# A graph kernel's edge counting: two of eleven PSUM moves go from ScalarE to VectorE, and GpSimd adds the identity in four pieces

**Trace summary.** The page is one execution under the profiler, slowest core; times in us unless marked ns, Lnnn a source line. Parts: engine busy times, 40 slices in busy tenths (PEclk is TensorE's granted clock), DMA queues, the critical chain, the costliest instruction groups (busy, mean ns, idle before and its releaser), DMA issues. The chain is left out here.

```text
span 2438.6 us, 84869 instructions
## 1 busy us (share of the span) xinstructions
PE 1997.3 (82%) x34483; PEld 1812.1 (74%) x34483; DVE 1935.8 (79%) x3406; ACT 1699.0 (70%) x2519; POOL 156.9 (6%) x116
## 2 busy tenths in 40 slices
PE   5588885997997996788768999889998899969745
PEld 5455553996997996678758999689996899959723
DVE  7699994887986987423389999899998999966854
ACT  6599995666666764110079999799996999937622
POOL 3222220000000000000010000000000000002500
PEclk9799997998998998898989999999999999989968
DMA  4266666442442340646423332233322333125201
GB/s 123 96 257 272 273 272 242 137 122 80 123 133 83 116 132 24 202 135 209 129 89 99 98 105 84 61 95 105 98 78 67 93 100 105 31 92 166 81 0 27
DMA packets 179031, 294.75 MB, mean 121 GB/s; under 512 B 6022, under 2 KB 158778, under 8 KB 178750
## 3 DMA queue, kind: packets, MB, share of 16 engines
q1 hardware_dynamic: 178138, 289.07, 36.0%
q0 software_dynamic: 624, 1.66, 0.2%
HBM read 206.04 MB, written 84.47 MB: 119 GB/s over the span
## 5 line engine op out<-in xcount | busy, mean ns | idle before, releaser
L1377 ACT ACTIVATE relmsk<-relad,relthr 125x625 bf16 (+1 forms) x1080 | 770.8, 808 | 19.2 <-DVE relsel L1434 18.4
L1584 PE MATMUL ps<-relmv,relsel 125*128 125x66 f16 x15000 | 736.0, 197 | 32.4 <-DVE relsel L1434 30.5
L1584 PEld LDWEIGHTS ps<-relmv,relsel 125*128 125x128 f16 x15000 | 684.4, 100 | 53.5 <-DVE relsel L1434 30.8
L1588 PE MATMUL ps<-relmv,relct 125*128 125x132 f16 x3750 | 543.9, 229 | 0.0
L1434 DVE TENSOR_TENSOR relsel<-relmsk,relct 125x1920 f16<-125x1920 bf16 (+1 forms) x375 | 422.4, 1127 | 12.4 <-ACT relmsk L1377 12.4
L1429 DVE SCALAR_TENSOR_TENSOR relsel<-relad,relthr,relct 125x625 f16<-125x625 f16 (+1 forms) x420 | 357.9, 861 | 7.8 <-DVE relnum L1463 6.4
L1588 PEld LDWEIGHTS ps<-relmv,relct 125*128 125x128 f16 x3750 | 246.4, 99 | 0.0
L614 ACT ACTIVATE stage<-ps 125x900 f32 (+1 forms) x275 | 232.2, 959 | 6.9 <-PE ps L555 6.9
L555 PE MATMUL ps<-col_room,lo_room 125*128 125x150 bf16 x1575 | 143.2, 232 | 39.3 <-ACT stage L614 29.8
L555 PEld LDWEIGHTS ps<-col_room,lo_room 125*128 125x128 bf16 x1575 | 111.0, 98 | 79.0 <-ACT stage L614 60.7
L478 DVE TENSOR_TENSOR lo_room<-iota_pair,window_lo 125x1536 bf16<-125x1536 f16 x150 | 133.8, 892 | 39.6 <-PE ps L555 37.0
(11 more groups left out here) (495 smaller groups left out, 2756.8 us busy)
## 6 DMA issues: line engine op xcount, KB each, us to landing
counts<-stage SPq DMA_DIRECT2D x75, 800.0 KB, 4.8
ct<-counts_all SPq DMA_DIRECT2D x75, 800.0 KB, 4.7
relct<-counts SPq DMA_DIRECT2D x75, 800.0 KB, 4.9
counts_all<-total SPq DMA_DIRECT2D x25, 800.0 KB, 7.1
stage<-counts_all SPq DMA_DIRECT2D x25, 800.0 KB, 4.7
g1ct<-counts_all SPq DMA_DIRECT2D x25, 800.0 KB, 4.6
g2ct<-counts_all SPq DMA_DIRECT2D x25, 800.0 KB, 4.6
relad<-ad_rows SPq DMA_DIRECT2D x12, 1250.0 KB
```

The lines of the kernel that those rows point to most:

```text
L1377: act.activation(msk[:, s % 5, n, :, 0:P], ad[:, bass.ds(g % 2, 1), h] .rearrange("p a (b d) -> p (a b) d", d=PAD)[:, :, 0:P], ACT.Relu, b ...
L1584: pe.matmul(K.ps[:, b, 2 * h * F:2 * (h + 1) * F], sel[:, s % 5, h, b], vs[:, (h * 2 + p) * 2 * F:(h * 2 + p + 1) * 2 * F], start=False, s ...
L1588: ins = pe.matmul(K.ps[:, b, 0:2 * HF].rearrange("p (h a f) -> p h a f", h=H, a=2)[:, :, 1], ct[0:P, s // 5, b, s % 5], vs[:, (4 + p) * HF ...
```

**Starting point.**

| | before |
|---|---|
| median of 3 runs | 2441.91 us (2440.58 to 2442.36) |
| the profiled execution's own time | 2440.58 us |
| its span in the profile | 2438.6 us |
| TensorE busy over the span | 1997.3 us, 82% |
| VectorE busy over the span | 1935.8 us, 79% |
| ScalarE busy over the span | 1699.0 us, 70% |
| GpSimd busy over the span | 156.9 us, 6% |

**Computes.**

```python
edge_index = jnp.stack([src, dst])
x = _layernorm(x + _L0_gnn_ref(x, edge_index, ...))               # 3 single-head attention layers
x = _layernorm(x + _L1_gnn_ref(x, edge_index, ...))               # 2 graph convolutions
x = _layernorm(x + _L2_gnn_ref(x, ..., edge_index, edge_type_3))  # 4 heads, 3 kinds of edge
x = _layernorm(x + _L3_gnn_ref(x, ..., edge_index, ...))          # attention over keys, then a feed-forward net
# each layer is built on sums over edges, such as
z = jax.ops.segment_sum(alpha[:, None] * h[src], dst, num_segments=N) + b[l]
```

**Change tried.** In every pass VectorE moves units 4 and 10 from PSUM, and ScalarE the other nine; unit 4 is moved after VectorE's chunk 3, and unit 10 after chunk 0 of the next pass, with one more after the last pass. The sums come after units 0, 2, 5 and 8 on TensorE (before: 0, 3, 6, 9), and ScalarE moves them after its units 1, 3, 6 and 9. GpSimd adds the identity with four instructions of 125x125 elements where there were two, of 125x375 and 125x125. A semaphore `taken_v` counts VectorE's moves. The branch for wide inputs, left out here, gets the same two moves.

```diff
@@ -417,7 +417,13 @@
     CHUNK = 12
     CHUNKS = [(CHUNK * c, min(CHUNK * c + CHUNK, PITCH)) for c in range(6)]
 
-    SUMS = {0: (2, True), 3: (3, True), 6: (0, False), 9: (1, False)}
+    BY_DVE = (4, 10)
+    by_act = [n for n in range(UNITS) if n not in BY_DVE]
+    acts = lambda n: sum(i <= n for i in by_act)
+
+    SUMS = {0: (2, True), 2: (3, True), 5: (0, False), 8: (1, False)}
+
+    TOTALS = {1: (2, True), 3: (3, True), 6: (0, False), 9: (1, False)}
 
     with ExitStack() as ctx:
         sb = lambda name, shape, dt: ctx.enter_context(nc.sbuf_tensor(name, shape, dt))
...
@@ -457,16 +463,23 @@
 
                     pool.wait_ge(moved, 4 * i + 7)
 
-                    own = stage[0:P, bass.ds(i % STAGES, 1), :, bass.ds(i, 1), 0:P].rearrange("p a r h d -> p (a r h) d")
-                    pool.tensor_tensor(own, own, K.ident16[0:P, 0:P].unsqueeze(1).to_broadcast([P, R, P]), ALU.add
-                                       ).then_inc(diag, 1)
-                    own = total[0:P, bass.ds(i % 2, 1), bass.ds(i, 1), 0:P].rearrange("p a h d -> p (a h) d")
-                    pool.tensor_tensor(own, own, K.ident16[0:P, 0:P].unsqueeze(1), ALU.add).then_inc(diag, 1)
+                    for own in [stage[0:P, bass.ds(i % STAGES, 1), r, bass.ds(i, 1), 0:P] for r in range(R)] + \
+                            [total[0:P, bass.ds(i % 2, 1), bass.ds(i, 1), 0:P]]:
+                        own = own.rearrange("p a h d -> p (a h) d")
+                        pool.tensor_tensor(own, own, K.ident16[0:P, 0:P].unsqueeze(1), ALU.add).then_inc(diag, 1)
                 pool.wait_ge(Q.mx, 2)
                 pool.partition_all_reduce(Q.gmax[:, 1], Q.gmax[:, 0], P, bass.bass_isa.ReduceOp.max).then_inc(Q.mxr, 1)
 
             @block.vector
             def _(v):
+                def move(i, n, block):
+
+                    v.wait_ge(counted, UNITS * i + (n + 1 if block == 0 else 0) + (UNITS if block == 0 else UNITS))
+                    slot = bass.ds((i % STAGES) if block == 0 else ((i + STAGES - 1) % STAGES), 1)
+                    out, got = unit_move(slot, n)
+                    v.tensor_copy(out, got).then_inc(taken_v, 1)
+
+                v.sem_inc(taken_v, 1)
                 wide = v.value_load(K.wide[0:1, 0:1], min_val=0, max_val=1)
                 with v.If(wide < 1):
                     with v.Fori(0, NB) as i:
...
@@ -482,6 +495,13 @@
                             v.tensor_tensor(col1[:, p0:p1], K.iota_pair[:].unsqueeze(1).to_broadcast(shape),
                                             window_col[:, bass.ds(i * (PITCH // 2) + p0, p1 - p0)].unsqueeze(2)
                                             .to_broadcast(shape), ALU.is_equal).then_inc(hot, 1)
+                            if c == 0:
+
+                                move(i, 10, -1)
+                            if c == 3:
+
+                                v.wait_ge(stored, 64 * i + 64)
+                                move(i, 4, 0)
                 with v.Else():
                     def wide_bank(i, k):
...
@@ -518,9 +546,11 @@
 
                     done = i - 1 if before else i
                     if before:
-                        pe.wait_ge(taken_a, UNITS * i + (9 if c == 2 else UNITS))
+                        pe.wait_ge(taken_a, 9 * i + (acts(8) if c == 2 else 9))
+                        pe.wait_ge(taken_v, 2 * i + (1 if c == 2 else 2))
                     else:
-                        pe.wait_ge(taken_a, UNITS * i + UNITS + 3 * c + 3)
+                        pe.wait_ge(taken_a, 9 * i + 9 + acts(3 * c + 2))
+                        pe.wait_ge(taken_v, 2 * i + (2 if c == 0 else 3))
                     slot = (i + STAGES - 1) % STAGES if before else i % STAGES
 
                     pe.wait_ge(moved, 4 * i + n + 1)
...
@@ -537,7 +567,12 @@
                         before, body = n - 3, i
                     else:
                         before, body = {0: 9, 1: 10, 2: 8}[n], i - 1
-                    pe.wait_ge(taken_a, UNITS * i + (UNITS if n >= 3 else 0) + before + 1)
+                    if before == 4:
+                        pe.wait_ge(taken_v, 2 * i + 3)
+                    elif before == 10:
+                        pe.wait_ge(taken_v, 2 * i + 2)
+                    else:
+                        pe.wait_ge(taken_a, 9 * i + (9 if n >= 3 else 0) + acts(before))
 
                 def target(n, j, rows=P):
...
@@ -581,7 +616,8 @@
                             if n in SUMS:
                                 add_up(i, list(SUMS).index(n), *SUMS[n])
 
-                pe.wait_ge(taken_a, UNITS * NB + UNITS)
+                pe.wait_ge(taken_a, 9 * NB + 9)
+                pe.wait_ge(taken_v, 2 * NB + 2)
                 pe.sem_inc(still, 1)
                 add_up(NB, 0, 2, True)
                 add_up(NB, 1, 3, True)
...
@@ -595,7 +631,7 @@
 
             @block.scalar
             def _(act):
-                act.sem_inc(taken_a, UNITS)
+                act.sem_inc(taken_a, 9)
 
                 def move_total(i, n, c, before):
                     act.wait_ge(summed, 4 * i + n + 1)
...
@@ -609,11 +645,12 @@
                 with act.Fori(0, NB) as i:
                     act.wait_ge(stored, 64 * i + 64)
                     for n in range(UNITS):
-                        act.wait_ge(counted, UNITS * i + UNITS + n + 1)
-                        out, got = unit_move(bass.ds(i % STAGES, 1), n)
-                        act.activation(out, got, ACT.Copy).then_inc(taken_a, 1)
-                        if n in SUMS:
-                            move_total(i, list(SUMS).index(n), *SUMS[n])
+                        if n in by_act:
+                            act.wait_ge(counted, UNITS * i + UNITS + n + 1)
+                            out, got = unit_move(bass.ds(i % STAGES, 1), n)
+                            act.activation(out, got, ACT.Copy).then_inc(taken_a, 1)
+                        if n in TOTALS:
+                            move_total(i, list(TOTALS).index(n), *TOTALS[n])
                 move_total(NB, 0, 2, True)
                 move_total(NB, 1, 3, True)
                 Q.exp_of_sources(act)
...
@@ -630,7 +667,7 @@
             def _(sp):
                 sp.sem_inc(stored, 64 * STAGES)
                 with sp.Fori(0, NB) as i:
-                    sp.wait_ge(diag, 2 * i + 2)
+                    sp.wait_ge(diag, 4 * i + 4)
 
                     sp.wait_ge(stored, 64 * i + 64 * STAGES)
                     for r in range(R):
```

More of the change, by code:

```diff
@@ L430, in count_edges @@
         col_wide = K.col_room[:, 0:SLOTS * BANKW].rearrange("p (s c) -> p s c", c=BANKW)
-        (hot, counted, taken_a, summed, diag, wide_hot, wide_used, moved, still) = (
-            S("count_" + n) for n in ("hot", "counted", "takena", "summed", "diag",
+        (hot, counted, taken_a, taken_v, summed, diag, wide_hot, wide_used, moved, still) = (
+            S("count_" + n) for n in ("hot", "counted", "takena", "takenv", "summed", "diag",
                                       "wide_hot", "wide_used", "moved", "still"))
@@ L500, in _ @@
                     with v.Fori(0, NB) as i:
-                        with v.Fori(0, BANKS) as k:
+                        move(i, 10, -1)
+                        with v.Fori(0, 10) as k:
                             wide_bank(i, k)
+                        v.wait_ge(stored, 64 * i + 64)
+                        move(i, 4, 0)
+                        with v.Fori(10, BANKS) as k:
+                            wide_bank(i, k)
+                v.wait_ge(counted, UNITS * NB + UNITS)
+                out, got = unit_move(slice((NB + STAGES - 1) % STAGES, (NB + STAGES - 1) % STAGES + 1), 10)
+                v.tensor_copy(out, got).then_inc(taken_v, 1)
                 link = Chain(v, Q.own)
```

**After the run.** The kernel now needs 1.9% more time.

The changed kernel takes 2488.25 us (median of 4 runs, 2486.23 to 2488.94) against 2441.24 us of the kernel before (4 runs, 2439.15 to 2442.36): a ratio of 1.0188, with a 95% interval of 1.0176 to 1.0201. It is 47 us slower. The profiled execution's span went from 2438.6 to 2485.3 us. Each ratio here is an estimate over the single runs and not the quotient of the two medians, from which it can differ by about 0.1%.

The account below looks back on a forecast made before the run. VectorE was to become the bound: 11.11 + 1.5 = 12.6 us a pass, less 0.45 for hidden adds, 12.15 us against 12.09, +1.5 us over 25 passes, start and draining cancelling; about 2442 us, range 2431 to 2454.

Parts of the forecast that it names:

- the pace of a pass is the busiest engine's load: Counting stage, 25 passes of 12.09 us: ScalarE's moves set the pace before, VectorE becomes the bound after.
- ScalarE's load: Counting stage: ScalarE, busy 11.57 us a pass, gives up one full and one half move, leaving about 10 us.
- VectorE's load: Counting stage: VectorE's 11.11 us plus 1.5 us for the two copies makes 12.6 us a pass.
- The copies: VectorE's copies from PSUM: 1.08 us for 900 elements, 0.61 for 450, about 1.5 us together after overlap.
- GpSimd's adds beside a copy: Counting stage: two adds of 0.42 us fit beside VectorE's copy of unit 4, giving back some 0.45 us a pass.
- 3 us gained at the start of the stage cancel 3 us of draining: Counting stage's ends: VectorE starts some 3 us ahead of ScalarE; about 3 us of draining follows, which cancels.
- The strongest slower case: Counting stage: no add hides, or VectorE waits for TensorE before copies; 12.6 us a pass, 2454 us; slower overall 0.32.

**Why the prediction was wrong.**

**The forecast was about no change, 2442 us within 2431 to 2454, and the kernel took 2488.25 us against 2441.24 before, a ratio of 1.0188.** The main cause is a ring of waits between TensorE and ScalarE that the new order of the sums makes. In the new order each of the four sums of a pass is moved to SBUF one unit later than TensorE makes it. So ScalarE first waits for and moves one more unit, and TensorE may not start the next sum until the last one has left the shared PSUM banks. From the start of one sum to the start of the next these four links measured 3.78, 2.86, 3.77 and 3.84 us, together the pass of 14.26 us, where it had been 12.09. That order alone, put into the kernel before with all moves left on ScalarE, gave a pass of 14.27 us and 2479.78 us, a ratio of 1.0164 (1.0147 to 1.0181): 41 of the 47 us. The changed kernel with only the old order put back took 2438.47 us, ratio 1.0007 (0.9983 to 1.0031). With the new places of the sums on TensorE but each moved at once it took 2447.0 us, ratio 1.0025 (1.0015 to 1.0036). With the first sum alone moved at once, one link fell from 3.78 to 2.62 us, the pass to 13.18 us and the time to 2461.28 us, ratio 1.0085.

**The step that failed: the pace of a pass is the busiest engine's load.** The prediction took ScalarE's load down to about 10 us a pass, VectorE's up to 12.6, and named VectorE the bound. It added up loads, and never followed the order of waits through the part of the diff that moved the sums and their moves apart; it priced that part at nothing. In the changed kernel no engine was full: VectorE was busy 12.71 us of 14.26, ScalarE 10.79, TensorE 9.54. (ScalarE's load was put 0.8 us too low, which cost nothing here.) A steady pass longer than every engine's load is the sign to look for a loop of waits.

**VectorE's load was right.** The copies were estimated at 1.08 and 0.61 us from smaller copies and took 1.10 and 0.63 us; the load without anything hidden was forecast at 12.6 us a pass and was 12.71. The Trainium skill, page "VectorE: DVE Perf Modes", section on the TRN2 errata, gives a copy out of PSUM as 120 cycles and, without a faster mode, one per element at 0.96 GHz, which makes an estimate of 1.06 and 0.59 us; the trace is 0.03 us above it on both.

**GpSimd's adds beside a copy: right without the ring, missed with it.** The prediction let 0.45 us a pass of adds hide beside VectorE's copy of unit 4, which left 12.15 us a pass. In the changed kernel none did: the adds wait for a sum that ScalarE moves, and began 0.14 us past the copy's end. With the old order of the sums put back, VectorE was busy all of a pass of 12.20 us, close to that 12.15. With VectorE's moves put alone into the kernel before, with its two adds, the large add began beside the copy and took 0.90 us, as long as without compares, and the pass was 12.3 us.

**With the old order put back the time, 2438.47 us, lies near the 2442 forecast, and that is in part luck.** The prediction let 3 us gained at the start of the stage cancel 3 us of draining. In that kernel the third pass began 9.2 us earlier than before, the 21 passes from there took 3.9 us more, and the stretch behind them 3.4 us more. The prediction's own terms, 2441.91 us and 1.5, add up to 2443.4 and not to 2442, which changes nothing in the argument.

**The strongest slower case named was the wrong one.** It said VectorE would wait for TensorE ahead of its copies, at 12.6 us a pass and 2454 us. It did wait, 1.5 us a pass, but as a result of the ring: the order of the sums alone, without any copy on VectorE, gave the same 14.27 us. With the first sum alone moved at once VectorE still waited 1.5 us a pass, ahead of unit 10 in place of unit 4, while the pass was 1.08 us shorter.

**The start of the stage was worth more than the 3 us allowed for it.** At the start of the stage in the kernel before, ScalarE waited 14.74 us for a store that a shut-out GpSimd add had delayed, and TensorE's granted clock fell to 0.50 meanwhile. With VectorE's two moves alone this wait was 6.22 us and the third pass began its add 11.6 us earlier. That is why the moves by themselves came to 2436.12 us, ratio 0.9987 (0.9977 to 0.9997), though their steady pass was 0.2 us longer. The changed kernel kept 1.9 us of this gain.

**What stays open:** with the sums in the new order but moved at once, passes were uneven and averaged 12.94 us over 21 passes, against 12.27 us over the same 21 in the old order with the same copies and adds (12.20 once steady). Six of the uneven passes show GpSimd's three adds at about 5.5 us, each followed by a pass of 14.4 to 15.8 us with a late store, five of them at a granted clock of 0.78 to 0.89. Whether the order of the sums causes that only by shifting the adds against VectorE's copies wasn't isolated. Of the changed kernel's 47 us, the 6 us that the order of the sums alone does not show lie at the start of the stage and behind it, and their cause is open too.

**What to carry to other kernels.**

When a change moves an instruction later in one engine's order, write down the loop it closes: who waits for it, what that one does next, and what must come back before the next round; the sum of that loop is a bound beside every engine's load. A buffer with a single copy, here one pair of PSUM banks for the sums, is best emptied right after it is filled, before the engine that empties it takes work that waits for the engine that fills it. An engine that is seen waiting is a cause only if removing its work shortens the time. Two tests go well together: put the suspected order alone into the old kernel, and shorten one link and look whether the links still add up to the pass.

**What the runs showed of the hardware.**

A GpSimd add and a VectorE compare shut each other out. The add of 125x375 elements takes 0.90 us without compares and 1.66 us among them, and the compare it meets goes from 1.09 to 1.79 us; beside a VectorE copy out of PSUM the add keeps its 0.90 us and the copy its 1.09. The Trainium skill, page "SBUF — State Buffer", section "Who interferes with whom", says that a VectorE instruction with two SBUF inputs contends with a GpSimd instruction that reads SBUF, over a pair of ports that it calls an exclusive lock, while a VectorE instruction with at most one SBUF input outside the two-port modes does not contend. The trace agrees with both: the compare has two SBUF inputs, the copy out of PSUM none.

Not expected was how long a GpSimd add can be kept out. Among unbroken compares the first add of the kernel before took 12.02 us, and in the changed kernel with the first sum alone moved at once the three small adds took about 5.4 us in every steady pass, where the steady passes of the changed kernel had 2.81 us. They ran from the end of the copy of unit 4 almost to the copy of unit 10, while the compares between kept the time that they take alone, 1.08 us for the one shown:

```profile
341.99 1.09 DVE L480 CAST stage<-ps 125x900 f32 x1
...
343.23 5.35 POOL L469 TENSOR_TENSOR stage<-stage,ident 125x125 f16 x3 [7.44 <-ACT total L643]
343.86 1.08 DVE L495 TENSOR_TENSOR col_room<-iota_pair,window_col 125x1800 bf16<-125x1800 f16 x1
...
348.54 0.41 POOL L469 TENSOR_TENSOR total<-total,ident 125x125 f16 x1
```

Here GpSimd pays for the meeting and VectorE nothing, and in the kernel before both pay. What decides between the two the runs do not show.
